# Graph attention on eight cores: an earlier load of Wv, first projections by parts, and a reordered tail

## What was changed

Sign and scale of the scores move from Wq into the mask-and-minimum instruction. Wv is loaded ahead of the stack transfers, the first mask tile ahead of Wq's second part, and that part is split into halves on GpSimd instead of VectorE. The first projections are issued product by product in a new order. In the tail the last group is attended in two parts (tiles 0 to 2, tile 3) instead of three, several VectorE, ScalarE and TensorE pieces change places, and GpSimd normalises tile 0.

```diff
@@ -27,7 +27,7 @@
 ACT = mybir.ActivationFunctionType
 
 P = 128
-NEG_EDGE = 1.0e30
+NEG_EDGE = -1.0e30
 EPS = 1e-5
 
 
@@ -45,10 +45,10 @@
     AHEAD = 3
     UNSTACKED = 8
     WARM_UP = 15
-    SCALE = -1.0 / float(np.sqrt(DK))
+    NEG_SCALE = -1.0 / float(np.sqrt(DK))
     LAST_G = NG - 1
     LAST = B * NG - 1
-    PARTS = ((0, 2), (2, 3), (3, 4))
+    PARTS = ((0, 3), (3, 4))
     assert (B, NT, DT, HG, NG) == (2, 4, 2, 4, 2)
 
     x_d = x.rearrange("b (t p) d -> b p t d", p=P)
@@ -189,6 +189,7 @@
         s_t_std = sem("s_t_std")
         s_t_inverse = sem("s_t_inverse")
         s_t_norm = sem("s_t_norm")
+        s_p_norm = sem("s_p_norm")
 
         STACKED = 3 * 16
 
@@ -222,7 +223,7 @@
 
         def av_part(p):
 
-            return (av_ps[:] if p < 2 else bank(B * STEPS - 1))[:, nodes(p)]
+            return (bank(B * STEPS - 1) if p else av_ps[:])[:, nodes(p)]
 
         def part_of(t):
             return [lo <= t < hi for lo, hi in PARTS].index(True)
@@ -267,8 +268,8 @@
             load_w("q0", wq)
             load_w("k0", wk)
             load_x(0, 1)
+            load_adj0(0)
             load_w("q1", wq)
-            load_adj0(0)
             load_w("k1", wk)
             load_adj0(1)
             load_adj0(2)
@@ -277,8 +278,8 @@
             sp.wait_ge(s_xlo, DT)
             load_x(1, 0)
             load_x(1, 1)
+            load_w("v", wv)
             stack(0, 0)
-            load_w("v", wv)
             stack(0, 1)
             load_w("o", wo)
             sp.wait_ge(s_mask0, NT)
@@ -294,9 +295,13 @@
             for t in range(NT):
                 sp.wait_ge(s_norm, t + 1)
                 sp.dma_start(out_d[0, :, t], out_sb[:, t, :]).then_inc(s_out, 16)
-            for t in (0, 1, 3):
-                sp.wait_ge(s_t_norm, t + 1)
+            def store_tile(t):
                 sp.dma_start(out_d[1, :, t], out_tiles[:, t]).then_inc(s_out, 16)
+
+            sp.wait_ge(s_p_norm, 1)
+            store_tile(0)
+            sp.wait_ge(s_t_norm, 2)
+            store_tile(3)
             sp.wait_ge(s_out, 16 * 2 * NT)
 
 
@@ -355,6 +360,14 @@
                 if DT - 1 in cs:
                     last.then_inc(s_qk, 1)
 
+            def first_product(name, dst, c, low_w, low_x, of, start=False, stop=False):
+
+                which, g = "qk".index(name[0]), int(name[1])
+                pe.wait_ge(s_xlo if low_x else s_xhi, c + 1)
+                pe.wait_ge((s_wlo if low_w else s_whi)[name], 1)
+                return pe.matmul(dst, (w_lo if low_w else w_hi)[:, which, c, cols(g)],
+                                 (xt_lo if low_x else xt_hi)[:, 0, c, of], start=start, stop=stop)
+
             def project_qk_first(which, g, dst, cs=range(DT), of=slice(0, N)):
 
                 name = "qk"[which] + str(g)
@@ -411,9 +424,6 @@
                     if p == 0:
 
                         pe.wait_ge(s_relu, LAST)
-                    if p == 1:
-
-                        pe.wait_ge(s_t_relu, 1)
                 for m in ms:
                     for h in range(HG):
                         c0 = (HG * LAST_G + h) * DK
@@ -488,12 +498,22 @@
             keep_busy(WARM_UP)
 
 
-            project_qk_first(0, 0, q_tile, (0,), of=cols(0))
-            project_qk_first(1, 0, work_ps[:, 0, :], (0,))
-            project_qk_first(0, 0, work_ps[:, 1, P:], (0,), of=slice(P, N))
-            project_qk_first(0, 0, q_tile, (1,), of=cols(0)).then_inc(s_qtile, 1)
-            project_qk_first(1, 0, work_ps[:, 0, :], (1,)).then_inc(s_qk, 1)
-            project_qk_first(0, 0, work_ps[:, 1, P:], (1,), of=slice(P, N)).then_inc(s_qrest, 1)
+            tile, rest, every = cols(0), slice(P, N), slice(0, N)
+            for wl, xl in ((0, 0), (0, 1), (1, 0)):
+                first_product("q0", q_tile, 0, wl, xl, tile, start=not (wl or xl))
+            for wl, xl in ((0, 0), (0, 1), (1, 0)):
+                first_product("q0", work_ps[:, 1, P:], 0, wl, xl, rest, start=not (wl or xl))
+            for wl, xl in ((0, 0), (0, 1), (1, 0)):
+                first_product("k0", work_ps[:, 0, :], 0, wl, xl, every, start=not (wl or xl))
+            for wl in (0, 1):
+                first_product("q0", q_tile, 1, wl, 0, tile)
+            for wl in (0, 1):
+                first_product("k0", work_ps[:, 0, :], 1, wl, 0, every)
+            first_product("q0", q_tile, 1, 0, 1, tile, stop=True).then_inc(s_qtile, 1)
+            first_product("k0", work_ps[:, 0, :], 1, 0, 1, every, stop=True).then_inc(s_qk, 1)
+            for wl, xl in ((0, 0), (1, 0)):
+                first_product("q0", work_ps[:, 1, P:], 1, wl, xl, rest)
+            first_product("q0", work_ps[:, 1, P:], 1, 0, 1, rest, stop=True).then_inc(s_qrest, 1)
             pe.wait_ge(s_const, 3)
             side_by_side(0)
             project_qk_first(0, 1, av_ps[:]).then_inc(s_qk, 1)
@@ -625,24 +645,18 @@
                         if s == 24:
                             attend(2, (3,))
 
-                        if s == 26:
+                        if s == 28:
                             pe.wait_ge(s_z, 2)
                             spread_part(0)
                             attend_part(0)
-                        if s == 29:
-                            spread_part(1)
-                            attend_part(1)
-                        if s == 28:
+                        if s == 30:
                             project_out_tile(0)
-                        if s == 31:
-                            project_out_tile(1)
-                        if s == 31:
-                            project_out_tile(2)
-                        if s == 31:
-                            project_out_base(3)
-
-            spread_part(2)
-            attend_part(2)
+
+            project_out_tile(1)
+            spread_part(1)
+            attend_part(1)
+            project_out_tile(2)
+            project_out_base(3)
             project_out_last(3)
 
 
@@ -757,20 +771,17 @@
                             copy_rden(1)
                         if s == 26:
                             copy_rden(2)
-                        if s == 28:
-                            copy_part_rden(0)
-                        if s == 30:
-                            copy_part_rden(1)
-            first_root()
+            copy_part_rden(0)
             copy_turned(1, STEPS - 2)
             copy_turned(1, STEPS - 1)
-            root(0)
-            root(1)
-            copy_part_rden(2)
-            root(2)
-            root(3)
-            act.wait_ge(s_t_norm, 3)
-            act.dma_start(out_d[1, :, 2], out_tiles[:, 2]).then_inc(s_out, 16)
+            first_root()
+            copy_part_rden(1)
+            for t in range(NT):
+                root(t)
+
+            for t in (1, 2):
+                act.wait_ge(s_t_norm, 2 * t - 1)
+                act.dma_start(out_d[1, :, t], out_tiles[:, t]).then_inc(s_out, 16)
 
 
         @block.vector
@@ -788,7 +799,7 @@
                     dve.wait_ge(s_turned, n - SLOTS + 1)
                 dve.wait_ge(s_scored, n + 1)
                 dve.tensor_tensor_reduce(
-                    probs[:, s % SLOTS, :], bank(n), mask[:, t, :], 1.0, 3.0e38,
+                    probs[:, s % SLOTS, :], bank(n), mask[:, t, :], NEG_SCALE, 3.0e38,
                     ALU.add, ALU.min, row_min[:, s:s + 1]).then_inc(s_masked, 1)
 
             def first_mask(t):
@@ -885,24 +896,23 @@
                 dve.wait_ge(s_t_stats, t + 1)
                 dve.bn_aggr(mean_var[1][:, t, :], stats[1][:, t, :]).then_inc(s_t_aggr, 1)
 
-            def normalise_tile(t):
+            def invert_deviation(t):
                 dve.wait_ge(s_t_std, t + 1)
                 dve.reciprocal(inverse[:, t:t + 1], deviation[:, t:t + 1]).then_inc(s_t_inverse, 1)
+
+            def normalise_tile(t):
                 dve.wait_ge(s_t_inverse, t + 1)
                 dve.tensor_scalar(out_tiles[:, t, :], sum_tile(t), mean_var[1][:, t, 0:1],
                                   inverse[:, t:t + 1], ALU.subtract, ALU.mult).then_inc(s_t_norm, 1)
 
             def split_w(name, high=True):
                 i, c = w_part(name)
-                scale = SCALE if i == 0 else 1.0
                 if high:
                     dve.wait_ge(s_w[name], 16)
-                    dve.tensor_scalar(w_hi[:, i, :, c], w_in[:, i, :, c], scale, None,
-                                      ALU.mult).then_inc(s_whi[name], 1)
+                    dve.tensor_copy(w_hi[:, i, :, c], w_in[:, i, :, c]).then_inc(s_whi[name], 1)
                 dve.wait_ge(s_whi[name], 1)
-                dve.scalar_tensor_tensor(out=w_lo[:, i, :, c], in0=w_in[:, i, :, c], scalar=scale,
-                                         in1=w_hi[:, i, :, c].bitcast(F32), op0=ALU.mult,
-                                         op1=ALU.subtract).then_inc(s_wlo[name], 1)
+                dve.tensor_tensor(w_lo[:, i, :, c], w_in[:, i, :, c], w_hi[:, i, :, c].bitcast(F32),
+                                  ALU.subtract).then_inc(s_wlo[name], 1)
 
```

(31 more changed lines are left out.)

## The computation

```python
# x (16, 512, 256), adj (16, 512, 512) int32, W* (256, 256), float32
def reference(x, adj, Wq, Wk, Wv, Wo):
    def heads(t): return t.reshape(b, n, 8, 32).transpose(0, 2, 1, 3)
    q, k, v = heads(x @ Wq), heads(x @ Wk), heads(x @ Wv)
    scores = jnp.einsum('bhnd,bhmd->bhnm', q, k) / sqrt(32)
    scores = jnp.where(adj.astype(bool)[:, None], scores, -jnp.inf)
    out = jnp.einsum('bhnm,bhmd->bhnd', softmax(scores), v)
    out = out.transpose(0, 2, 1, 3).reshape(b, n, 256)
    return layernorm(x + relu(out) @ Wo)
```

## Baseline

| | |
|---|---|
| median of 3 runs | 106.42 us (106.35 to 109.09) |
| profiled execution | 106.25 us, span 104.5 us (cores: 102.3 to 104.5) |
| busy share | TensorE 90%, VectorE 77%, ScalarE 74%, GpSimd 37% |
| chain that ended last | PE 66%, DMA 9%, SP's queue 9%, VectorE 7% |
| mask and minimum (L790) | 62 at 683 ns, VectorE |
| copy of the transposes (L806, L667) | 31 at 685 ns on VectorE, 33 at 574 ns on ScalarE |
| exp (L657) | 64 at 724 ns, ScalarE |

### Profiler output for the unedited kernel

One profiled execution on the slowest core, in us unless ns is written; L12 is line 12 of the kernel. 1 busy time (PEld: TensorE's weight loads), 2 busy tenths in 40 slices (PEclk: granted clock), 3 DMA queues, 4 the chain that ended last, 5 costly groups with the idle time before them and its releaser, 6 DMA issues.

```text
span 104.5 us, 2237 instructions; the slowest of 8 cores (102.3 to 104.5 us)
## 1 busy us (share of the span) xinstructions
PE 94.2 (90%) x735; PEld 68.7 (66%) x735; DVE 80.3 (77%) x218; ACT 76.9 (74%) x189; POOL 38.4 (37%) x46
## 2 busy tenths in 40 slices
PE   5978989999599999999999999999999999999810
PEld 2346558688499888836589993737994737789600
DVE  1323899999856998968799997779949699588860
ACT  4212369999969899996989999886959487479310
POOL 3000467000700099997099920005300005139910
PEclk9999999999999999999999999999999999999975
DMA  2669818967995770268857693000000042000364
GB/s 43 184 162 295 281 45 203 210 137 238 216 213 102 210 284 0 55 158 202 198 196 169 151 206 83 0 9 0 0 0 0 0 116 94 3 0 0 113 204 94
DMA packets 9372, 12.74 MB, mean 122 GB/s; under 512 B 1168, under 2 KB 4752, under 8 KB 9360
## 3 DMA queue, kind: packets, MB, share of 16 engines
q1 hardware_dynamic: 9216, 12.46, 45.2%
q10 hardware_dynamic: 144, 0.13, 0.4%
HBM read 5.24 MB, written 1.05 MB: 60 GB/s over the span
## 4 chain that ended last, share of the span: by engine, by line
PE 66%; DMA 9%; SPq 9%; DVE 7%; issue 2%; POOL 2%; ACT 1%; DVEq 0%
PE tr_ps L347 20%; PE sc_ps L333 11%; PE av_ps L400 11%; SPq L262 8%; DMA xt_in<-in_x_t 6%; PE work_ps L377 6%; DMA w_in<-in_L_gnn_Wv 3%; PE work_ps L446 3%; PE work_ps L353 3%; DVE probs L790 3%; PE av_ps L420 2%; PE work_ps L387 1%; PE work_ps L436 1%; POOL w_lo L1005 1%; DVE probs_t L806 1%
## 5 line engine op out<-in xcount | busy, mean ns | idle before, releaser
L657 ACT ACTIVATE probs<-probs,row_min 128x512 f32<-128x512 f32 x64 | 46.2, 724 | 7.0 <-DVE row_min L790 6.9
L790 DVE CUSTOM_DVE_ANT_0 probs<-sc_ps,mask 128x512 f32<-128x512 f32 x62 | 41.9, 683 | 9.5 <-PE sc_ps L333 8.5
L347 PE MATMUL tr_ps<-ident,probs 128*128 128x128 f32 x256 | 38.4, 274 | 0.7 <-DVE probs_t L806 0.5
L347 PEld LDWEIGHTS tr_ps<-ident,probs 128*128 128x128 f32 x256 | 30.8, 140 | 7.4 <-DVE probs_t L806 1.5
L333 PE MATMUL sc_ps<-stacks 96*128 96x512 f32 x56 | 25.6, 458 | 0.0
L667 ACT COPY probs_t<-tr_ps 128x512 f32<-128x512 f32 x33 | 18.8, 574 | 4.9 <-PE tr_ps L347 4.7
L806 DVE COPY probs_t<-tr_ps 128x512 f32<-128x512 f32 x31 | 21.2, 685 | 0.0
L333 PEld LDWEIGHTS sc_ps<-stacks 96*128 96x128 f32 x56 | 10.6, 189 | 6.6 <-issue 5.4
L657 ACT ACTIVATION_READ_ACCUMULATOR probs<-probs,row_min 128x1 f32 x64 | 12.3, 192 | 0.0
L400 PE MATMUL av_ps<-probs_t,v_sb 128*32 128x512 f32 x96 | 11.7, 599 | 0.0
L1003 POOL CAST w_hi<-w_in 128x512 fp32r<-128x512 f32 (+1 forms) x3 | 1.6, 544 | 26.5 <-DMA w_in<-in_L_gnn_Wk 9.8
(11 more groups left out here) (133 smaller groups left out, 141.7 us busy)
## 6 DMA issues: line engine op xcount, KB each, us to landing
stacks<-qk_parts SPq DMA_DIRECT2D x48, 128.0 KB, 2.4
xt_in<-in_x_t SPq DMA_DIRECT2D x4, 256.0 KB, 4.2
adj_in<-in_adj SPq DMA_DIRECT2D x4, 256.0 KB, 7.9
adj_in<-in_adj SPq DMA_DIRECT2D x1, 1024.0 KB, 7.2
xt_in<-in_x SPq DMA_DIRECT2D x2, 512.0 KB, 4.1
out<-w_in SPq DMA_DIRECT2D x4, 128.0 KB, 2.0
out<-adj_in SPq DMA_DIRECT2D x3, 128.0 KB, 2.7
w_in<-in_L_gnn_Wq SPq DMA_DIRECT2D x2, 128.0 KB, 5.1
```

The source lines that it names most:

```text
L347: last = pe.transpose(tr_ps[:, n % 2, cols(m)], probs[:, n % SLOTS, cols(m)], ident[:])
L657: act.activation(probs[:, s % SLOTS, :], probs[:, s % SLOTS, :], ACT.Exp, bias=row_min[:, s:s + 1], scale=-1.0, accum_out=den[:, g, HG * t ...
L790: dve.tensor_tensor_reduce(probs[:, s % SLOTS, :], bank(n), mask[:, t, :], 1.0, 3.0e38, ALU.add, ALU.min, row_min[:, s:s + 1]).then_inc(s_ ...
```

## Measured

Run time went down by 1.0%.

The changed kernel took 105.86 us as the median of 14 runs (105.45 to 107.22). The kernel before, run beside it, took 108.41 us (106.35 to 110.22); its first three runs had given 106.42. The ratio of changed to before is 0.9898 (95% interval 0.9859 to 0.9937): 1.0% faster. Every ratio here leaves out runs more than 1.5% above the fastest of the same kernel, or with one die over 1% longer at a lower clock, while the medians hold all runs.

A forecast was written before the change was run, and what follows sets the result against it. VectorE was taken to bound the kernel to about 28 us, then TensorE, at the end a chain of both. 106.4 - 1.8 (front) + 0.6 (tail) = 105.2 us, range 104.0 to 106.3.

The forecast's parts named there:

- the 1.2 us for the wait for Wv: Front: TensorE's 1.19 us wait for the low half of Wv should vanish, as Wv leaves before twelve stack transfers.
- a loss of 0.6 us in the tail: Tail: later last product and four VectorE pieces after it, less perhaps 0.2 us from stores, lose 0.6 us.
- 0.65 us won ahead of it: Front: K products not needing x's late half go first, so the first mask-and-minimum starts about 0.65 us earlier.
- I count most of both: 0.65 + 1.2 = 1.8 us: Front: earlier first mask-and-minimum plus the vanished Wv wait, mostly kept because TensorE is the chain from there to 65 us.
- VectorE for the limit up to 28 us: Front: VectorE was taken to limit the kernel up to about 28 us, then TensorE.
- VectorE's copy of step 27: Tail: attention of three tiles waits for this transposed copy, behind 0.42 + 0.37 us of statistics, ending near 90.6 us.
- TensorE stood 0.70 us in the slowest core: Tail: TensorE, which had no gap at the large attention, was to stand for about 1 us.
- the last product came 0.37 us later: Tail: hiding the last rectification returns 0.44 us and fewer stalls follow, so the last product comes only some 0.15 us later.
- the last normalisation 0.64 us later: Tail: VectorE's four pieces in a row after the last product end about 0.8 us after the old end at 101.36.
- The stores, which should give back 0.2 us: End of the tail: graph 0's stores are over by then, which gives back perhaps 0.2 us.
- The rival that did not come: Tail: larger attention delays last transposes, square-root table load the last rectification; loses over 2 us, 106.8 us; no separate chance given.

## Looking back

### Why the prediction was right or wrong

**The main cause is the load of Wv.** The change issues it ahead of the transfers that lay out the halves of q and k, where it had stood between them. With that load alone put back the kernel took 107.09 us, ratio to the kernel before 1.0021, and the whole gain was gone; the changed kernel, run again beside it, had 105.19 us and 0.9879. With the load alone moved and everything else as before, the kernel took 105.30 us where the kernel before took 108.07 beside it. TensorE had stood 1.06 to 1.94 us, by core, in front of its first product with Wv, and stands no more. Of the rest of the change, the new first projections and what goes with them win about 0.5 us behind the early load, and the tail loses about as much.

**The time was right, in part by luck.** 105.2 us was forecast, with 104.0 to 106.3 as the range; the medians were 105.86 and 105.19 us. The sum started from 106.4 us, the median of three runs, while the kernel before had 108.41 us over 14 runs and 107.45 and 108.07 later. The base was 2.0 us too low and the gain 1.35 us too small, and the two misses mostly cancel in the time.

**The step that failed is the 1.2 us for the wait for Wv.** The forecast took this term from the idle time that one row of one core printed (1.19 us), and with a loss of 0.6 us in the tail and 0.65 us won ahead of it came to a change of 1.2 us in all. The medians moved by 2.55 us (108.41 to 105.86); the ratio, 1.0%, is about the 1.1% forecast. Put back alone, the wait cost 1.9 us on the median (105.19 to 107.09), and 1.4% by the ratios. Three things make it dearer than the term:

- Its length over the eight cores. From graph 1's first K projection to the first product with Wv the kernel before took 7.79 us as a mean and the changed kernel 6.16: 1.6 us. On core 1 it took 8.33, that is 2.2 us more.
- The slowest of eight cores is timed. In the runs behind the ratio of 0.9879, the change took 0.87 us off the mean core (103.80 to 102.93) and 1.37 us off the slowest (104.77 to 103.40).
- The clock. With the load of Wv put back, one core stood 2.38 us, was granted 0.50 of the clock in a stretch after it, and ended at 106.2 us where the others ended at 103.1 to 105.1. At least one core had a mean granted clock under 0.98 in 14 of 30 runs with the wait and in 2 of 35 without. The forecast put this at nothing.

How the difference of 2.55 us divides between the three is not shown: the clocks of the runs of the kernel before with the median of 108.41 us were not recorded, and only one traced core shows the fall behind the wait.

**"I count most of both: 0.65 + 1.2 = 1.8 us" was near the sum, with other terms.** From the arrival of the second half of x to the first product with Wv the way went from 20.52 to 18.84 us in the traces before and after, 1.68 us less as a mean of the cores, and it was 18.73 to 19.06 in four further traces with the same front. The first projections by parts shortened the way to the first mask-and-minimum from 4.64 to 4.07 us on cores where nothing else intervened, and by 0.55 us as a mean. Then a cost came that the forecast did not have: from there to graph 1's first K projection the cores took 0.49 us longer. VectorE's third mask conversion went from 0.42 us on every core to between 0.57 and 1.44, because GpSimd now splits Wv, already loaded, at that moment. It is 0.42 us on all cores with the load put back, and 0.90 as a mean with the load alone moved. The missing wait, 1.6 us instead of 1.2, made up for it. On the clock of the span only 1.13 us showed between the two traces, as x came 0.55 us later in the one after. Its arrival varied by as much between traces of like kernels (7.27 to 7.94 us as means); whether the new load order moves it was not tried. The forecast also took VectorE for the limit up to 28 us. In the kernel before the chain that ended last ran there through twelve issues of SyncE's queue (14.21 to 22.88 us) and the load of Wv behind them (to 26.32). So the parts do not add up one by one: with the load of Wv put back, the other edits of the front won 0.27 us by the same count (20.25), and the load alone won 1.07 (19.45).

**The tail was right in kind and near in size.** The forecast said that three tiles attended together must wait for VectorE's copy of step 27, with two pieces of statistics moved in front of it, and that this costs 0.6 us. With the old tail behind the new front the kernel took 104.73 against 105.19 us, 0.46 us less. With only the two pieces put back behind the copy, the end of VectorE's work came 0.66 us earlier, counted from the third full rectification (15.29 us, where the old tail had 15.31 and the changed kernel 15.95), which is all that the new tail had lost. So the statistics are the cause; what the larger part and the new order cost and win besides adds up to nothing. The copy ended 4.47 us after that rectification, which on the old clock is 90.5 us, as the forecast had it (90.6). Other steps inside missed: TensorE stood 0.70 us in the slowest core (0.31, 0.14 and 0.25) and not 1; the last product came 0.37 us later, not 0.15; the last normalisation 0.64 us later, not 0.8. The stores, which should give back 0.2 us, took 2.88 us from the last normalisation to the end as a mean, against 2.67 before and 3.05 with the old tail behind the new front. That variation hides any such gain.

**The rival that did not come.** A delay of the last transposes and the square-root table load were to cost the tail over 2 us. The last transposes did wait behind the larger attention (they ended 9.60 us after the third full rectification, 8.70 before), and VectorE waited 0.49 us for ScalarE before the last rectification. TensorE worked through the output of tile 2 and the base of tile 3 meanwhile, and the tail lost 0.64 us.

### What to carry to other kernels

Issue a small load that another engine must still prepare ahead of a long train of transfers, not in its middle: here twelve transfer issues of 0.6 us each stood before 256 KB that TensorE waited for. Price a wait of TensorE over all cores and not from the slowest one's row, allow for what its clock may do after it on the worst of eight, and take more than three runs of the kernel before to see that spread. When an attention or any large piece is merged, list which last copy it now waits for, and keep work that nobody needs yet (here the statistics) behind that copy.

### What the runs showed of the hardware

TensorE's clock after a wait is not a function of the wait alone. With the load of Wv put back, one core that had stood 2.38 us was granted 0.78, 0.50 and 0.86 of the full clock in the three stretches of 2 us from 28 us on (the wait ended at 28.52), and another core of the same execution, which had stood 2.42 us, kept 1.00. The Trainium skill, "TensorE: Matmul & The Clock Gate", section "HAM oscillation — how this bites in real kernels", describes longer waits for a transfer that throttle TensorE again, so that the next tile starts cold. The first core did so after its shorter wait, and the second did not.

An instruction of VectorE that makes a bf16 mask from int32 takes 0.42 us alone and, in the changed kernel, up to 1.44 us beside GpSimd. Core 3 in the timeline, first of the kernel before, where GpSimd has nothing at that time, then of the changed kernel:

```profile
18.23 0.42 DVE L796 TENSOR_SCALAR mask<-adj_in 128x512 bf16<-128x512 int32 x1
```

```profile
17.36 0.61 POOL L1011 CAST w_hi<-w_in 128x512 fp32r<-128x512 f32 x1
...
17.43 0.82 DVE L807 TENSOR_SCALAR mask<-adj_in 128x512 bf16<-128x512 int32 x1
...
18.05 1.33 POOL L1013 TENSOR_TENSOR w_lo<-w_in,w_hi 128x512 fp32r<-128x512 f32 x1
```

The mask starts 0.07 us after GpSimd's cast of Wv and ends 0.28 us after the cast does. The Trainium skill, "SBUF — State Buffer", section "SBUF: two separate sides", says that the port pair which VectorE and GpSimd share is an exclusive lock for a whole instruction, taken on VectorE's side by its two-port modes or by two inputs in SBUF, and that the one that comes second is fully blocked. These rows agree: the mask lasts until the cast is over and a little more. Where the mask started first, it took 0.42 us. The mask-and-minimum, which reads its scores from PSUM, stayed at 683 ns in both kernels.
